# Values' matmuls moved from one batch to two batches behind their scores, six probability tiles in place of four

**Trace summary.** One profiled execution on the slowest core, in us unless ns is written; L12 is line 12 of the kernel. 1 busy time (PEld: TensorE's weight loads), 2 busy tenths in 40 slices (PEclk: granted clock), 3 DMA queues, 4 the chain that ended last, 5 costly groups with the idle time before them and its releaser, 6 DMA issues.

```text
span 2203.4 us, 49359 instructions; the slowest of 8 cores (2184.6 to 2203.4 us)
## 1 busy us (share of the span) xinstructions
PE 2065.7 (94%) x17714; PEld 1052.7 (48%) x17714; DVE 1010.3 (46%) x1725; ACT 1354.7 (61%) x1638; POOL 159.2 (7%) x290
## 2 busy tenths in 40 slices
PE   5999997999988989999999999999999999999997
PEld 2443443445544544555555554555455544444443
DVE  5366774775246764433443335323533271532603
ACT  3445776778866787777777777777777703122130
POOL 2101110110001110000000000000000010000100
PEclk8899999999999999999999999999999999999999
DMA  8979999777345653432342234322432140221301
GB/s 244 261 222 265 253 276 267 201 228 205 108 154 150 180 180 122 129 89 64 110 147 84 64 93 156 87 59 77 138 112 66 38 142 29 101 72 45 108 2 67
DMA packets 163385, 297.05 MB, mean 135 GB/s; under 512 B 48080, under 2 KB 80848, under 8 KB 163152
## 3 DMA queue, kind: packets, MB, share of 16 engines
q1 hardware_dynamic: 121296, 144.18, 23.2%
q0 software_dynamic: 41856, 149.71, 21.9%
HBM read 229.34 MB, written 67.37 MB: 135 GB/s over the span
## 4 chain that ended last, share of the span: by engine, by line
PE 75%; DVE 8%; issue 6%; ACT 5%; DMA 4%; SPq 0%; DVEq 0%; ACTq 0%; POOL 0%; POOLq 0%
PE pF L913 16%; PE pF L923 12%; PE pS L842 11%; PE pO L862 10%; PE pS L923 6%; PE pS L913 5%; PE pF L792 4%; ACT s_PT L1233 4%; PE pF L786 3%; PE pF L904 2%; DMA s_kv<-KV 2%; PE pS L792 2%; DVE s_st L940 1%; DVE s_st L941 1%; PE pS L904 1%
## 5 line engine op out<-in xcount | busy, mean ns | idle before, releaser
L1233 ACT ACTIVATE s_PT<-pS,s_cneg 128x1024 bf16<-128x1024 f32 (+3 forms) x1152 | 1136.5, 1042 | 346.8 <-PE pS L842 344.3
L862 PEld LDWEIGHTS pO<-s_kv,s_PT 128*128 128x128 bf16 x8448 | 335.4, 98 | 151.4 <-issue 34.5
L842 PE MATMUL pS<-s_q,s_kv 64*128 64x512 bf16 (+3 forms) x2304 | 358.8, 369 | 46.3 <-ACT s_PT L1233 26.8
L862 PE MATMUL pO<-s_kv,s_PT 128*128 128x65 bf16 x8448 | 355.8, 194 | 17.1 <-DVE s_PT L1037 16.1
L913 PE MATMUL pF<-s_ln3T,s_w1q 128*128 128x512 bf16 x1536 | 366.8, 380 | 1.4 <-DVE s_hT L1110 1.4
L923 PE MATMUL pF<-s_w2q,s_hT 128*128 128x512 fp8e4 x1376 | 331.0, 382 | 15.3 <-DVE s_z L1094 11.9
L1110 DVE TENSOR_SCALAR s_hT<-pF,s_b1T 128x512 bf16<-128x512 f32 x160 | 120.0, 750 | 262.7 <-PE pF L913 262.0
L1173 ACT ACTIVATE s_rstd<-s_st,s_eps 128x1 f32<-128x1 f32 x128 | 37.8, 295 | 318.9 <-DVE s_st L943 318.7
L913 PEld LDWEIGHTS pF<-s_ln3T,s_w1q 128*128 128x128 fp8e4 x1536 | 135.4, 98 | 191.6 <-issue 53.3
L923 PEld LDWEIGHTS pF<-s_w2q,s_hT 128*128 128x128 bf16 x1376 | 121.9, 98 | 184.1 <-issue 64.6
L842 PEld LDWEIGHTS pS<-s_q,s_kv 64*128 64x128 bf16 x2304 | 110.5, 93 | 127.2 <-issue 83.8
(11 more groups left out here) (117 smaller groups left out, 1551.7 us busy)
## 6 DMA issues: line engine op xcount, KB each, us to landing
s_kv<-KV SPq DMA_DIRECT2D x288, 260.0 KB, 2.9
s_gbuf<-w POOLq DMA_DIRECT2D x128, 512.0 KB, 6.7
s_xb<-x SPq DMA_DIRECT2D x32, 512.0 KB, 8.5
s_xr<-x POOLq DMA_DIRECT2D x32, 512.0 KB, 5.7
X<-s_z POOLq DMA_DIRECT2D x32, 512.0 KB, 3.5
s_tb<-X POOLq DMA_DIRECT2D x32, 512.0 KB, 6.2
y<-s_y POOLq DMA_DIRECT2D x32, 512.0 KB, 3.0
KV<-s_stV SPq DMA_DIRECT2D x16, 528.0 KB, 6.2
```

Source lines behind the costliest of these rows:

```text
L842: m = e.matmul(pS[n % 2][:, par * 512 + lo:(par + 1) * 512], kv[ro, (c % 4) * 128:(c % 4 + 1) * 128], s_q[q % 3][ro, lo:512], start=True, ...
L862: m = e.matmul(pO[par][:, t * 128:t * 128 + 65], s_PT[n % 4][:, par * 512 + t * 128:par * 512 + (t + 1) * 128], kv[:, vo:vo + 65], start=( ...
L1233: e.activation(hv(s_PT[n % 4][:])[:, :, lo:512], hv(pS[n % 2][:])[:, :, lo:512], AF.Exp, bias=s_cneg[:, pr:pr + 1], scale=0.125).then_inc( ...
```

**Old kernel.**

| what | value |
|---|---|
| time, median of 3 (lowest to highest) | 2199.05 us (2198.36 to 2199.84) |
| the profiled execution's own time | 2205.25 us |
| its span, slowest core (all cores) | 2203.4 us (2184.6 to 2203.4) |
| TensorE matmuls busy | 2065.7 us, 94% |
| ScalarE busy | 1354.7 us, 61% |
| VectorE busy | 1010.3 us, 46% |
| exponentials (line 1233) | 1152, 1042 ns each |
| values' matmuls (line 862) | 8448, 194 ns each |
| triangle multiplications (line 1037) | 256, 285 ns each |

**Task.**

```python
B, T, H, D = 8, 4096, 16, 64
def attn(x):
    q, k, v = (heads(x @ W.T + b) for W, b in ((Wq, bq), (Wk, bk), (Wv, bv)))
    a = softmax(where(causal, einsum("bhqd,bhkd->bhqk", q, k) / sqrt(D), -inf))
    return merge(einsum("bhqk,bhkd->bhqd", a, v)) @ Wo.T + bo
def quantize(W):
    return clip(round(W / (mean(abs(W)) + 1e-5)), -1, 1)
def ffn(x):
    h = relu(x @ quantize(W1).T + b1)          # 1024 -> 4096
    return h @ quantize(W2).T + b2             # 4096 -> 1024
x = x + layernorm(attn(layernorm(x)))
x = x + layernorm(ffn(layernorm(x)))
```

**Modification.**

`LAG` is the number of chunks by which the values' matmuls follow the scores: 4 where it was 2. The plan emits the values' matmuls of chunks n-4 and n-3 in the batch with the scores of n and n+1, and with them the reload of the K and V tile; the normalisation of a finished pair of heads moves from the first to the second batch of the next pair. The triangle multiplications stay one batch behind the scores. `NPT` = 6 tiles of probabilities replace 4. After the last scores, four chunks of values' matmuls are left in place of two.

```diff
--- before.py
+++ after.py
@@ -18,6 +18,8 @@
 EPS = 1e-5
 NW = 24
 NST = 6
+LAG = 4
+NPT = LAG + 2
 NB = 5
 DENSE = 3
 RATE_P = 6.0
@@ -318,12 +320,12 @@
                     steps.append(("mask", m))
             rate = RATE_P if state["proj"] else RATE
             done = fill(rate, g, pr)
-            for m in (n - 2, n - 1):
+            for m in (n - LAG, n - LAG + 1):
                 if m >= 0:
                     steps.append(("pv", m))
                     if m % 4 == 3 and m // 4 + NB < len(chunks) // 4:
                         steps.append(("kvload", m // 4 + NB))
-            if q > 0 and b == 0:
+            if q > 0 and b == LAG // 2 - 1:
                 steps.append(("norm", q - 1))
             at_end()
             behind(done)
@@ -349,7 +351,7 @@
     done = fill(RATE, NG, 1)
     for m in (n - 2, n - 1):
         steps.append(("mask", m))
-    for m in (n - 2, n - 1):
+    for m in range(n - LAG, n):
         steps.append(("pv", m))
     steps.append(("norm", q - 1))
     at_end()
@@ -475,7 +477,7 @@
 
         s_kv = [sb(st, f"s_kv{i}", [128, KVW], BF16) for i in range(NB)]
         s_q = [sb(st, f"s_q{i}", [128, 512], BF16) for i in range(3)]
-        s_PT = [sb(st, f"s_PT{i}", [128, 1024], BF16) for i in range(4)]
+        s_PT = [sb(st, f"s_PT{i}", [128, 1024], BF16) for i in range(NPT)]
         s_rc = sb(st, "s_rc", [128, 8], F32)
         s_ot = [sb(st, f"s_ot{i}", [128, 512], BF16) for i in range(2)]
         s_oT = [sb(st, f"s_oT{i}", [128, 1024], BF16) for i in range(2)]
@@ -860,7 +862,7 @@
                         vo = 512 + (c % 4) * VW + par * (VW // 2)
                         for t in range(max(0, c - 4 * g), 4):
                             m = e.matmul(pO[par][:, t * 128:t * 128 + 65],
-                                         s_PT[n % 4][:, par * 512 + t * 128:par * 512 + (t + 1) * 128],
+                                         s_PT[n % NPT][:, par * 512 + t * 128:par * 512 + (t + 1) * 128],
                                          kv[:, vo:vo + 65], start=(c == 0 and t == 0),
                                          stop=(c == 4 * g + 3))
                     m.then_inc(t_pv, 1)
@@ -1032,7 +1034,7 @@
                     n = s[1]
                     g, pr, c = chunks[n]
                     e.wait_ge(a_exp, n + 1)
-                    sl = bass.AP(s_PT[n % 4], (c - 4 * g) * 128, [[1024, 128], [512, 2], [1, 128]])
+                    sl = bass.AP(s_PT[n % NPT], (c - 4 * g) * 128, [[1024, 128], [512, 2], [1, 128]])
                     t2 = bass.AP(s_tri, 0, [[128, 128], [0, 2], [1, 128]])
                     e.tensor_mul(sl, sl, t2).then_inc(v_mask, 1)
                 elif s[0] == "norm":
@@ -1228,9 +1230,9 @@
                     g, pr, c = chunks[n]
                     lo = max(0, c - 4 * g) * 128
                     e.wait_ge(t_qk, n + 1)
-                    if n >= 4:
-                        e.wait_ge(t_pv, n - 3)
-                    e.activation(hv(s_PT[n % 4][:])[:, :, lo:512], hv(pS[n % 2][:])[:, :, lo:512], AF.Exp,
+                    if n >= NPT:
+                        e.wait_ge(t_pv, n - NPT + 1)
+                    e.activation(hv(s_PT[n % NPT][:])[:, :, lo:512], hv(pS[n % 2][:])[:, :, lo:512], AF.Exp,
                                  bias=s_cneg[:, pr:pr + 1], scale=0.125).then_inc(a_exp, 1)
                 elif s[0] == "rs":
                     rstd(ln_no[s[1]])
```

**Predicted.** TensorE was taken to set the pace in the attention, the change only shortening waits. Sum: 2199 - 16 (triangle wait) + 8 (fill's eviction waits) + 3 (K and V reload) = 2194 us, range 2184 to 2205 us.

**Outcome.** Run time stayed within half a per cent, down by 0.47%.

With the values' matmuls two batches behind, the kernel takes 0.9953 of the time before, with a 95% interval of 0.9935 to 0.9970: 2199.05 us become 0.9953 x 2199.05 = 2188.7 us (2184.8 to 2192.5). The ratio rests on the three executions of the changed kernel, 2187.63, 2189.01 and 2189.82 us, in which the granted clock of no die was lowered; in the three others that of one die was, and they are left out.

A forecast was written before the change was run, and what follows sets the result against it.

The forecast's parts named there:

- one term of the sum: In the attention's fill: about half of the 16.1 us was to reappear as waits for VectorE's evictions, adding 8 us.
- the reason given for VectorE's lateness: In the attention: VectorE reaches the triangle multiplication late because a layer norm or an eviction stands ahead of it.
- The wait for the triangle: TensorE's wait in the attention for VectorE's triangle multiplication, 16.1 us in 19 waits, was to all but vanish.
- The later reload of K and V: In the attention: the reload goes out one batch later, lengthening TensorE's wait of 12.1 us; 3 us allowed.
- The feared run of reloads behind blocked stores: Slower case: several reloads slide behind stores, waits grow from 12 to about 30 us, mask waits return as eviction waits; 2208 us.
- The moved normalisation: In the attention: moving the normalisation, like the four last values' matmuls, was to cost next to nothing.

**Why the prediction was right in direction and range, and half as large as the gain.**

The forecast was 2194 us, a gain of 5 us, in a range of 2184 to 2205 us. Measured were 2188.7 us, a gain of 10.3 us. The range holds it, and the mechanism, one more batch of slack taking away TensorE's wait for the triangle, was right; one term of the sum was sized wrongly, and the reason given for VectorE's lateness was wrong in the main.

The main cause of the gain is that TensorE no longer waits for VectorE's triangle multiplication of the diagonal chunks: 15.6 us over the attention, in the mean of the 8 cores, became 0.0. Two runs show that this is the cause. With the triangle moved a batch later as well, so that it stood again just ahead of the values, the wait came back (20.9 us) and the time with it, to 1.0022 of before (interval 1.0005 to 1.0039). With the triangle left out of the kernel before, the time fell to 0.9931 (0.9910 to 0.9952), with no change to the place of the values.

Point by point:

- The wait for the triangle was to all but vanish. Right: from 15.6 us to nothing. A batch takes TensorE some 2.6 us where fill is at hand (in the trace before, the fills of two batches in a row start at 850.15 and 852.79 us), and the longest of these waits was 2.1 us.
- VectorE was to reach the triangle late because a layer norm or an eviction stands ahead of it. Mostly wrong: 11.4 of the 15.6 us came directly behind the reduction or the quantisation of feed-forward weights, 1.2 to 1.3 us each, which the plan spreads among VectorE's other work in the attention; 4.2 us came behind a layer norm, nothing directly behind an eviction. The sum did not hang on it.
- About half of that wait, 8 us, was to turn up as the fill's wait for evictions by the same late VectorE (the fill is the other work between scores and values). This is the step that failed, a term of the sum that was mis-sized. All waits of the fill for VectorE together went from 33.2 to 34.7 us, 1.5 us for the 8, and that is a single new wait for quantised weights (1.8 us a core); without it they are 32.8 us, so nothing turned up as a wait for evictions. The forecast took a lateness that one consumer cannot wait out to be one that the next consumer meets as well. Why the fill does not meet it is argued from the program and not tested: a job of the fill needs the PSUM tile of the job before the last, and so has slack of its own. Nor is it a rule that nothing comes back: with the triangle left out of the kernel before, 5.8 of the 15.6 us came back, but as the scores' wait for ScalarE's exponentials (26.8 to 32.6 us).
- The later reload of K and V was to cost 3 us. About right: that wait grew by 2.1 us (9.5 to 11.6). With the reload alone put a batch later in the kernel before it grew by 1.3 us, and the time did not measurably change (1.0006, 0.9988 to 1.0024). The feared run of reloads behind blocked stores, up to 30 us, did not come: no core waits more than 14.3 us.
- The moved normalisation was to cost next to nothing. Not quite: the transposes of the attention's output wait 4.9 us for their load, where it was 3.3 us, and 5.1 us in the other kernel that has the normalisation moved, against 3.2 to 3.9 us in the four without. The values wait 2.2 us for the normalisation itself, where it was 0.7 us. Together it is 3.1 us that the sum did not have.

The sum with the measured waits, each from one profiled execution, is -15.6 + 1.5 + 2.1 + 3.1 - 2.0 (scores for the exponentials, 26.8 to 24.8 us) = -10.9 us, beside the 10.3 us of the time. All waits of TensorE together fell by 11.4 us. The other half of the change, six tiles for probabilities in place of four, gives nothing by itself (0.9988, 0.9972 to 1.0004); by the order of the plan it is what lets the values stand a batch further back, though the change with four tiles was not run.

The Trainium skill, page "Perfetto Trace Analysis", section "Optimization Strategy", says that a repeating gap on the engine that should be saturated can mean too few buffers. Here the repeating gap was in front of the values' matmuls, and two more tiles alone left 15.4 us of it; the runs put the cause in the order of work, and the tiles are only what a better order needs.

What stays open: whether the changed kernel could gain the few us more that leaving the triangle out showed, since the two intervals overlap; and how much of the gain is a second effect of the values' new place. The scores wait less for the exponentials where the values stand two batches behind: up to 600 us it is 3.9 us in the changed kernel and 4.3 us with its triangle moved later, but 8.0 us in the kernel before and 11.4 us in that without the triangle. With the triangle late this gained nothing in the time; no run shows what it gains where there is no triangle wait. Moving the weights' work out of the triangle's way in VectorE's order was not tried either.

**What to carry to other kernels.**

Where an engine that sets the pace waits briefly and often for a busy engine with an order of its own, put one more step of work between producer and consumer, and check that the producer itself is not moved back with the consumer: in this kernel that undid the whole gain. When sizing the gain, do not assume that the other engine's lateness must reappear at the next wait; look at how much slack the next consumer has (here a second PSUM tile) against the length of single waits (here 2.1 us at most), and at what else the faster engine then catches up with (with the triangle left out, 5.8 of 15.6 us went to the exponentials). Read from the profile what the late engine was doing just before: here it was mostly the preparation of weights. Buffers added without a changed order moved nothing that could be measured.

**What the runs showed that was not expected.**

Of the chip, nothing. Of the schedule, that the triangle moved back by a batch made TensorE wait longer than in the kernel before, 20.9 us after 15.6 us, though its input was ready earlier: on the slowest cores VectorE sat idle ahead of the triangle for an exponential for 34.8 us in 26 waits there, and for 80.4 us in 52 waits before. An input that is ready sooner did not help, because what held the triangle was the work ahead of it in VectorE's own order. Why the wait grew beyond its old size was not tested; its growth, 5.3 us, is about what the scores' wait for the exponentials lost, 5.0 us, as it would be if TensorE only came earlier to the same late triangle.
